# A decoder layer on eight cores: the first step's projections in plain fp32, low parts of weights moved to GpSimd, the context's maximum in pieces, and a reordered chain before the experts

## What was changed

The normalised columns of the first batch are copied once in plain fp32 and split from there; the key and the two query units of step 0 and the values of batch 0 multiply plain fp32 columns by the weights as they were loaded, without splitting. The weights are loaded straight into the memory in which their low part will stand, so the staging buffers and their waits are gone, and each piece has semaphores of its own. The low parts of wq0 and wv move from VectorE to GpSimd, wo0's and wv's to later turns. The output product has a second PSUM bank from step 12 on, and the order of the loads, the number of warm-up and bridge products, the place of the small additions before the inverse roots, the context's maximum and its scaling change. Before the experts the cross product moves between the two column products, two copies go, and each chunk's gate product is made one chunk earlier.

```diff
-WARM_START, WARM_NORMED, WARM_KEY = 3, 2, 1
-BRIDGE_KEY, BRIDGE_QUERY, BRIDGE_TURN, BRIDGE_PROBS, BRIDGE_ROWS, BRIDGE_SCORES = 1, 4, 4, 2, 2, 0
+WARM_START, WARM_NORMED = 8, 1
+BRIDGE_KEY, BRIDGE_QUERY, BRIDGE_TURN, BRIDGE_PROBS, BRIDGE_ROWS, BRIDGE_SCORES = 3, 4, 4, 3, 3, 3
+OWN_BANK_FROM = 12
...
+        def o_bank(s, blk):
+            return own_o_ps if blk and s >= OWN_BANK_FROM else o_ps[:]
...
                 def load_piece(name):
-                    if split_no[name] >= STAGES:
-                        sp.wait_ge(weight_lo, split_no[name] - STAGES + 1)
-                    sp.dma_start(stage[:, split_no[name] % STAGES, :], src).then_inc(piece_loaded[n], 16)
+                    sp.dma_start(w_raw(name), src).then_inc(piece_loaded[piece_no[name]], 16)
...
-                for b in range(1, B):
-                    load_x(b)
-                for name in split_order[2:4]:
-                    load_piece(name)
+                load_piece("wq1")
+                load_piece("wv")
+                load_x(1)
+                load_piece("wq2")
+                load_piece("wq3")
                 sp.dma_start(ctx_raw[:], ctx_in).then_inc(ctx_loaded, 16)
...
-                for name in split_order[4:]:
+                for name in OUTS:
                     load_piece(name)
-                sp.wait_ge(weight_lo, len(PIECES))
+                for b in range(2, B):
+                    load_x(b)
...
+                def plain_proj(kind, t, bank):
+                    name = {"K": "wk", "V": "wv", "Q": "wq0"}[kind]
+                    w = w_raw(name).rearrange("p (a n) -> p a n", a=CC)
+                    pe.wait_ge(plain_ready, TPB)
+                    pe.wait_ge(piece_loaded[piece_no[name]], 16)
+                    if kind == "V":
+                        for cc in range(CC):
+                            last = nc.tensor.matmul(bank, xnt_plain[:, cc, t * P:(t + 1) * P], w[:, cc, :],
+                                                    start=cc == 0, stop=cc == CC - 1)
+                    else:
+                        for j in range(1 if kind == "K" else 2):
+                            ds = slice((2 * t + j) * D, (2 * t + j + 1) * D)
+                            for cc in range(CC):
+                                last = nc.tensor.matmul(bank[:, j * T:(j + 1) * T], w[:, cc, ds], xnt_plain[:, cc, :],
+                                                        start=cc == 0, stop=cc == CC - 1)
+                    last.then_inc(proj_full, 1)
...
# values: the second half of the steps from 12 on no longer waits for the first half's low part
-                    wait(pe, o_lo_done, 2 * s + blk)
+                    wait(pe, o_lo_done, 2 * s + (blk if s <= OWN_BANK_FROM else blk - 1))
...
# TensorE, before the experts
-                for cc in range(CC):
+                def columns(cc):
                     for n in range(CC):
                         last = nc.tensor.matmul(x3_ps[:, cc, :], ctx_c[:, n, cc * P:(cc + 1) * P], xqt[:, n, :], ...)
-                last.then_inc(x3_full, 1)
+                columns(0)
                 pe.wait_ge(xqt16_done, 1)
                 for cc in range(CC):
                     last = nc.tensor.matmul(cross_ps, xqt16[:, cc, :], ctx_q[:, cc, :], ...)
                 last.then_inc(cross_full, 1)
+                columns(1).then_inc(x3_full, 1)
...
                 for c in range(CHUNKS + 2):
                     if c < CHUNKS:
-                        if c:
-                            hidden(c, GATE, gate_ps, silu_done, gate_full)
                         hidden(c, UP, up_ps, h_ready, up_full)
+                    if c + 1 < CHUNKS:
+                        hidden(c + 1, GATE, gate_ps, silu_done, gate_full)
                     if 1 <= c <= CHUNKS:
                         turn(c - 1)
...
# ScalarE, start and turns
-                split_piece("wq0")
+                act.wait_ge(plain_ready, TPB)
+                nc.scalar.activation(xnt_hi[:], xnt_plain[:], ACT.Copy).then_inc(first_high, 1)
                 key(0)
+                split_piece("wq1")
                 query(0, 0)
-                split_piece("wq1")
                 query(0, 1)
                 key(1)
-                split_piece("wv")
...
-                split_piece("wo0")
+                split_piece("wq0")
...
+                    if turn == 2:
+                        split_piece("wo0")
+                    if turn == 1:
+                        split_piece("wv")
...
+                    if turn == CTX_AFTER - 1:
+                        ctx_multiply()
...
# VectorE, start and turns
+                dve.wait_ge(first_high, 1)
+                lower(xnt_lo[:], xnt_plain[:], xnt_hi[:]).then_inc(first_low, 1)
+                dve.wait_ge(proj_full, unit_no[("K", 0, 0)] + 1)
                 lower_piece("wk")
-                normed(0, 0)
-                normed(0, 1)
-                lower_piece("wq0")
                 key(0)
                 query(0, 0)
                 rotate_key(0)
+                query(0, 1)
                 lower_piece("wq1")
-                query(0, 1)
                 key(1)
                 rotate_query(0, 0)
-                lower_piece("wv")
                 rotate_query(0, 1)
...
-                    if turn == 5:
-                        ctx_largest()
+                    if turn in (3, 4):
+                        ctx_largest(turn - 3)
+                    if turn in (4, 5):
+                        ctx_largest(turn - 2)
...
-                chain(nc.vector.tensor_copy(logits_sb[:], logits_ps))
-                chain(nc.vector.max(top8[:], logits_sb[:]))
+                chain(nc.vector.max(top8[:], logits_ps))
...
-                chain(nc.vector.tensor_copy(top_no[:], top_at[:, 0:TOP_K]))
...
# GpSimd
-                lower_piece("wo0")
+                lower_piece("wq0")
...
+                    if turn == 1:
+                        lower_piece("wv")
-                    if 3 <= turn <= 5:
+                    if 2 <= turn <= 5:
                         lower_piece(f"wo{turn - 2}")
...
+                    chain(nc.gpsimd.tensor_scalar(var_two[:, ts], mean_var_two[:, ts, 1], LN_EPS, None, ALU.add))
```

More of the change, by code:

```diff
@@ L107, in bass_decoder_layer @@
     unit_no = {u: n for n, u in enumerate(projection_units())}
-    act_no = {u: n for n, u in enumerate([u for u in projection_units() if u[0] not in "AO"])}
+    act_no = {u: n for n, u in enumerate([u for u in projection_units() if u[0] not in "AO" and u[:2] != ("X", 0)])}
     PROJ = ["wk", "wq0", "wv", "wq1", "wq2", "wq3"]
@@ L113, in bass_decoder_layer @@
     piece_no = {name: n for n, name in enumerate(PIECES)}
-    split_order = ["wk", "wq0", "wq1", "wv", "wq2", "wo0", "wq3", "wo1", "wo2", "wo3"]
-    split_no = {name: n for n, name in enumerate(split_order)}
     GATE, UP, DOWN = 0, 1, 2
@@ L182, in bass_decoder_layer @@
         ctx = ExitStack()
-        stage = sb(ctx, "stage", [P, STAGES, 1024], F32)
         ctx_raw = sb(ctx, "ctx_raw", [P, B, CC * C], F32)
         ctx_tmp = sb(ctx, "ctx_tmp", [P, CC * C], F32)
+        xnt_plain = sb(ctx, "xnt_plain", [P, CC, T], F32)
         ctx.close()
@@ L194, in bass_decoder_layer @@
         proj_hi = sb(ctx, "proj_hi", [P, len(PROJ), 1024], F32R)
+        plain = ExitStack()
+        proj_raw = sb(plain, "proj_raw", [P, len(PROJ), 1024], F32)
+        plain.close()
         proj_lo = sb(ctx, "proj_lo", [P, len(PROJ), 1024], F32R)
@@ L206, in bass_decoder_layer @@
         out_hi = sb(ctx, "out_hi", [P, len(OUTS), 1024], F32R)
+        plain = ExitStack()
+        out_raw = sb(plain, "out_raw", [P, len(OUTS), 1024], F32)
+        plain.close()
         out_lo = sb(ctx, "out_lo", [P, len(OUTS), 1024], F32R)
@@ L314, in bass_decoder_layer @@
         xn_ready = sem("xn_ready")
-        weight_hi = sem("weight_hi")
-        weight_lo = sem("weight_lo")
+        plain_ready = sem("plain_ready")
+        first_high = sem("first_high")
+        first_low = sem("first_low")
+        piece_high = [sem(f"piece_high{n}") for n in range(len(PIECES))]
+        piece_low = [sem(f"piece_low{n}") for n in range(len(PIECES))]
         proj_full = sem("proj_full")
@@ L410, in w_flat, with freed, w_raw @@
             return (proj_hi, proj_lo)[part][:, PROJ.index(name), :]
+        def freed(u):
+            return u + 1 - TPB
+        def w_raw(name):
+            return out_raw[:, OUTS.index(name), :] if name[1] == "o" else proj_raw[:, PROJ.index(name), :]
         def high_chunk(c):
@@ L508, in proj @@
                     bank = proj_ps[:, u % 2, :]
-                    wait(pe, proj_free, u - 1)
+                    wait(pe, proj_free, freed(u - 2))
+                    if kind in "KQV" and which == 0:
+                        plain_proj(kind, t, bank)
+                        return
                     if kind == "X":
@@ L521, in proj @@
                     name = {"K": "wk", "V": "wv"}.get(kind, f"wq{which % HK}")
-                    pe.wait_ge(proj_free, unit_no[("X", b, TPB - 1)] + 1)
```

(72 more changed lines are left out.)

40 lines of the change are left out of this document (18 added, 22 removed).

## What the kernel has to compute

```python
# x, ctx: (4, 256, 256), fp32
x = x + attn(layernorm(x))
x = x + xattn(layernorm(x), ctx)
x = x + ffn(layernorm(x))

def attn(x):                     # 16 heads of 128 for queries, 4 for keys and values
    q, k, v = x @ q_kernel, x @ k_kernel, x @ v_kernel
    q, k = rope(q), rope(k)
    # a block of 128 queries sees its own block and the one before it, with a banded mask
    probs = softmax(mask(q @ k.T / sqrt(128)))
    return (probs @ v) @ out_kernel

def xattn(x, w):                 # both quantised to fp8 (e4m3) by the largest |value| of the whole tensor
    return fp8_dq(x) @ fp8_dq(w) + bias          # batch by batch

def ffn(x):                      # 32 experts of width 96, 4 chosen for each token
    rw, sel = top_k(softmax(x @ router_w.T), 4)
    rw = rw / sum(rw)
    return sum(weight(e) * ((silu(x @ gate_w[e].T) * (x @ up_w[e].T)) @ down_w[e].T) for e in range(32))
```

## The kernel as it stood

| | |
|---|---|
| time, median of 3 runs | 283.04 us (282.28 to 283.56) |
| profiled execution, its time | 283.11 us |
| its span, slowest core | 281.3 us (cores 279.5 to 281.3) |
| granted TensorE clock | 0.994 to 1.000 of full |
| TensorE busy | 260.2 us (92%) |
| VectorE busy | 242.4 us (86%) |
| ScalarE busy | 219.2 us (78%) |
| GpSimd busy | 192.8 us (69%) |
| share of the chain that ended last | TensorE 64%, VectorE 20%, ScalarE 8% |

### Profiler output for the unedited kernel

How to read it: one execution, slowest core, us unless ns; L and a number is a source line. 1 busy time by engine, 2 the same in 40 slices (tenths; PEclk the granted TensorE clock), 3 DMA queues, 4 the chain that set the end, 5 groups by cost and what they waited for, 6 DMA issues and landing times.

```text
span 281.3 us, 5730 instructions; the slowest of 8 cores (279.5 to 281.3 us)
## 1 busy us (share of the span) xinstructions
PE 260.2 (92%) x1847; PEld 237.7 (84%) x1847; DVE 242.4 (86%) x660; ACT 219.2 (78%) x566; POOL 192.8 (69%) x161
## 2 busy tenths in 40 slices
PE   5587789899999989999989999999999999999996
PEld 2376578798999979999989998999999988778995
DVE  0749979999999899889998898979998789768983
ACT  1377689999998979697789897989888979447631
POOL 0038669956699968759776578668486859719980
DMA  6887312000020000000000003600049100491000
GB/s 115 288 217 223 87 66 75 2 0 3 1 78 0 0 2 1 2 1 0 2 1 2 0 3 97 242 0 2 0 140 325 43 2 0 131 317 58 1 3 19
DMA packets 4637, 17.96 MB, mean 64 GB/s; under 512 B 768, under 2 KB 1664, under 8 KB 3456
## 3 DMA queue, kind: packets, MB, share of 16 engines
q1 hardware_dynamic: 4608, 17.60, 20.3%
HBM read 17.47 MB, written 0.13 MB: 63 GB/s over the span
## 4 chain that ended last, share of the span: by engine, by line
PE 64%; DVE 20%; ACT 8%; issue 5%; DMA 2%; POOL 0%; DVEq 0%; ACTq 0%; POOLq 0%
PE proj_ps L501 17%; PE acc_ps L501 12%; PE o_ps L501 9%; PE score_ps L501 6%; PE pt_ps L567 5%; PE score_ps L554 3%; ACT probs L919 3%; DVE q_rot L1156 2%; DMA x_res<-x_in 2%; PE gate_ps L501 2%; PE up_ps L501 2%; PE acc L797 2%; DVE q_rot L1139 2%; ACT swap L863 2%; DVE pt_lo L1113 2%
## 5 line engine op out<-in xcount | busy, mean ns | idle before, releaser
L919 ACT ACTIVATE probs<-probs,row_max 128x128 f32<-128x128 f32 (+1 forms) x128 | 57.2, 450 | 7.2 <-DVE row_max L1175 6.4
L1625 POOL TENSOR_TENSOR probs<-probs,row_inv 128x512 f32<-128x512 f32 (+1 forms) x32 | 49.1, 1534 | 9.0 <-DVE row_inv L1198 9.0
L1598 POOL TENSOR_TENSOR swap<-swap,sin_sb 128x512 f32<-128x512 f32 x32 | 45.4, 1417 | 8.0 <-ACT swap L864 7.8
L501 PE MATMUL proj_ps<-xnt_hi,proj_hi 128*128 128x256 f32 x160 | 47.7, 298 | 3.1 <-DVE q_rot L1139 1.1
L501 PE MATMUL proj_ps<-xnt_hi,proj_lo 128*128 128x256 f32 x160 | 45.2, 283 | 0.0
L501 PE MATMUL proj_ps<-xnt_lo,proj_hi 128*128 128x256 f32 x160 | 45.2, 283 | 0.0
L1156 DVE TENSOR_TENSOR q_rot<-q_rot,swap 128x512 f32<-128x512 f32 x32 | 38.1, 1190 | 0.1
L501 PEld LDWEIGHTS proj_ps<-xnt_hi,proj_hi 128*128 128x128 f32 x160 | 30.7, 192 | 5.3 <-DVE q_rot L1139 1.9
L501 PE MATMUL acc_ps<-out_hi,o_hi 128*128 128x256 f32 x120 | 33.8, 282 | 0.0
L501 PE MATMUL acc_ps<-out_lo,o_hi 128*128 128x256 f32 x120 | 33.5, 279 | 0.0
L501 PE MATMUL acc_ps<-out_hi,o_lo 128*128 128x256 f32 x120 | 33.5, 279 | 0.0
(11 more groups left out here) (279 smaller groups left out, 825.0 us busy)
## 6 DMA issues: line engine op xcount, KB each, us to landing
raw_middle<-expert_in SPq DMA_DIRECT2D x3, 1152.0 KB, 11.5
raw_end<-expert_in SPq DMA_DIRECT2D x3, 1152.0 KB, 13.0
raw_early<-expert_in SPq DMA_DIRECT2D x2, 1152.0 KB, 9.3
stage<-wq_in SPq DMA_DIRECT2D x4, 512.0 KB, 5.6
stage<-wo_in SPq DMA_DIRECT2D x4, 512.0 KB, 4.3
x_res<-x_in SPq DMA_DIRECT2D x4, 256.0 KB, 7.1
ctx_raw<-ctx_in SPq DMA_DIRECT2D x1, 1024.0 KB, 8.6
stage<-wk_in SPq DMA_DIRECT2D x1, 512.0 KB, 8.4
```

The source lines that it names most:

```text
L501: last = nc.tensor.matmul(dst, a, b_, start=start and n == 0, stop=stop and n == 2, skip_group_check=skip)
L919: last = nc.scalar.activation(p, p, ACT.Exp, bias=row_max[:, s % 2, h, blk:blk + 1], scale=-1.0, accum_out=row_sum[:, s % 2, h, blk:blk + 1])
L1598: nc.gpsimd.tensor_tensor(v, v, sin_sb[:].unsqueeze(1).to_broadcast([P, 2, T]), ALU.mult).then_inc(rope_sin, 1)
L1625: nc.gpsimd.tensor_tensor(p, p, inv, ALU.mult).then_inc(prob_norm, 1)
```

## Forecast, written ahead of the run

TensorE was taken to set the pace from about 56 us, leaving savings only outside that stage: 283.04 - 1.8 (start) - 1.0 (end) - 0.7 (context and bank) = 279.5 us, range 277.2 to 281.9.

## Timing with the edit

Run time went down by 1.1%.

The changed kernel takes 280.53 us (median), the kernel before 283.02 us in the same comparison; the ratio is 0.9886, with a 95% interval of 0.9849 to 0.9924.

The account below looks back on a forecast made before the run.

Parts of the forecast that it names:

- the context and the second output bank: Context's maximum in pieces and second output bank in the last four steps: about 0.7 us together, from TensorE's idle time.
- 1.8 us remains: At the start: first scores about 3 us earlier, 1.2 us of that eaten by added work, leaving a 1.8 us saving.
- The lead of the first scores: At the start: plain fp32 and less VectorE splitting bring the first scores about 3 us earlier.
- What is given back: GpSimd's splits of wv and wo0, ScalarE's two high parts and added bridges eat 1.2 us of the start's 3.
- the strongest way to no gain: Two pieces on full GpSimd delay normalised probabilities and TensorE by 4.8 us, giving 283.1 us; within 0.5% had chance 0.13.
- The added bridges: Added bridge products are TensorE work too, counted within the 1.2 us eaten from the start's 3 us.
- TensorE setting the pace: From about 56 us TensorE is busy 43.93 of 44.00 us, so only time outside that stage can be saved.
- The end: Second chunk's gate product fills TensorE's 0.58 us wait, and two 0.2 us copies leave VectorE's chain: about 1.0 us together.
- The forecast's microsecond for more passes: At the start, plain fp32 costs TensorE about a microsecond for more passes, in a stage where it idles.

## Review

### Why the prediction was right in its time and wrong in its parts

**The time.** I forecast 279.5 us (277.2 to 281.9), faster. It is 280.53 us against 283.02. The parts that make up this gain are not those of the forecast's sum: the start, put at 1.8 us, gave nothing, and the context and the second output bank, put at 0.7 us together, gave 2.40. That these two errors, of 1.8 and 1.7 us, cancelled is luck.

**The main cause.** The gain comes from VectorE's long operations for the context (its maximum and its scaling before it is quantised), from the second PSUM bank for the output product and from the order before the experts, not from the start. With all of these undone and only the new start left, the kernel took 283.66 us, ratio to before 1.0018 (0.9999 to 1.0038): nothing. With the context's operations alone put back it took 282.05 us, 1.5 us over the changed kernel, and the stretch from step 4 to step 8 grew by 1.57 us in the mean of the eight cores (steps are counted here by ScalarE's copies of the transposed probabilities, which mark the same place of the work in every kernel). These two kernels differ only in the bank and in the order before the experts, and between them the stretch from step 8 to the middle of step 15 took 83.54 against 82.71 us, and from there to the end 49.18 against 48.24: the bank is worth 0.83 us, as the order acts only later, and the order 0.94.

**The start: "1.8 us remains" is the step that failed.** It had two halves, both mis-sized.

- The lead of the first scores, put at 3 us, was 1.77 us (33.50 to 31.73 us from the first transposed columns to the first transposed block of probabilities; 2.05 to 2.42 us in the four other kernels that are alike up to there). On the clock the first scores began at 23.58 us in the mean of the cores instead of 24.68. The key did begin 1.70 us earlier, counted from the columns, but ScalarE now splits wq1 ahead of the first query's swap, and on core 3 it stood 2.01 us until wq1 had landed. I had looked at which engine the work moved to and not at its order on ScalarE. With the split put behind the two queries the stretch took 30.54 us, a lead of 2.96: the 3 us were there but for this wait.
- What is given back, put at 1.2 us, was 2.03 us. It is read from the first block of step 0 to the last of step 4, 58.26 us before and 60.29 after. The largest piece is ScalarE's high part of wv in turn 1: without wv's split, with GpSimd's parts already cut, the distance of the first two transposed blocks fell from 7.64 to 6.70 us, before the change it was 6.69. GpSimd's parts of wv and wo0, which I had called the strongest way to no gain at 4.8 us, cost about 0.3 us by themselves (with them cut, the last block of step 2 and the first of step 3 stand 3.12 us apart instead of 3.41). The added bridges cost nothing that shows: with the old numbers the stretch took 60.35 us, with the new 60.29. About 0.25 us is a meeting of VectorE and GpSimd on four of the eight cores, told in the last section. About 0.55 us (58.81 us without all these parts against 58.26) stays open: 0.32 of it lies between the first two blocks of step 1, where ScalarE's high part of wo0 now stands (at 51.51 us, between blocks at 51.03 and 58.20, on core 3 of the kernel without wv's split), 0.21 between steps 2 and 3. That part of wo0 is a candidate, and leaving it out was not tried.

That both ScalarE and GpSimd were full between 42 and 56 us had been noted in the forecast; the full engine that mattered was ScalarE (13.79 of 14.00 us), not GpSimd (13.53).

**The context and the bank: forecast 0.7 us together, measured 1.57 and 0.83.** I sized both from TensorE's idle time between 215 and 245 us, but the context's maximum and scaling stand at 99.5 and 142 us, where the forecast had TensorE setting the pace and nothing to save, from a row that ends at 100 us. There the trace of before had TensorE waiting 1.23 us behind a VectorE reduction of 2.27 us, and two scaling operations on VectorE of which the changed kernel leaves it one. The next row, of 45 us in which TensorE was 97% busy, hid it:

```profile
100.00:145.00 45.00, 43.77 (x333) 41.21 (x332) 43.05 (x125) 36.19 (x102) 34.28 (x31) 1.00 0.00 1
```

```profile
99.52 2.27 DVE L1320 TENSOR_REDUCE amax_row<-ctx_raw 128x1 f32<-128x2048 f32 x1
101.83 0.80 DVE L1322 COPY ctx_amax_wide<-amax_row 128x128 f32<-128x128 f32 x1
...
104.43 0.44 PE L515 MATMUL proj_ps<-ident,xn 128*128 128x128 f32 x2 [1.23 <-DVE q_rot L1139]
```

The first row is busy time of TensorE, its weight loads, VectorE, ScalarE and GpSimd in the window, the others are VectorE's and TensorE's timelines in turn 5, all of the kernel before, core 3. What the maximum and the scaling are worth apart was not measured.

**The end: forecast 1.0 us, and the order before the experts gave it.** From the transposition of the row maximum to the last operation core 3 took 34.80 us before (243.90 to 278.70) and 33.83 after (241.63 to 275.46), 0.97 us less, and 1.01 us less in the mean of the cores. The gate product of the second chunk fills TensorE's wait, as forecast, and the moved column product itself gains about 0.2 us. But ahead of it, between the middle of step 15 and this transposition, 0.35 us is lost, from 14.25 to 14.60 us in the mean, and the kernel with only the new start left, which has one bank, loses the same. The small addition before the inverse root moved from VectorE to GpSimd, where it stands behind the low parts of the experts, and those end 0.16 us later than before, counted from the middle of step 15; this fits the loss, and was not tried alone. GpSimd's and VectorE's timelines of the kernel before, core 3:

```profile
240.88 1.84 POOL L437 TENSOR_TENSOR low_middle<-raw_middle,high_rotated 128x768 fp32r<-128x768 f32 x1
242.83 0.69 POOL L1646 TENSOR_TENSOR rstd_two<-var_two,minus_half 128x2 f32<-128x2 f32 x1
...
242.13 0.62 DVE L1268 TENSOR_SCALAR var_two<-mean_var_two 128x2 f32<-128x2 f32 x1
```

and the chain of waits of the changed kernel, core 3:

```profile
232.47 7.81 POOL low_middle L450 x4
240.28 0.19 POOL var_two L1704
...
240.55 0.72 POOL rstd_two L1705
...
241.63 0.34 PE small_ps L780
```

With the second bank TensorE's last output product ends another 0.74 us earlier against step 15, and that is lost: GpSimd's low parts end 13.25 us after the middle of step 15 with two banks and 13.24 with one (the new start alone), and the transposition waits for them through the addition and the inverse root. On core 3 TensorE was through at 240.30 us with its warm-up products and waited 1.33 us; before, it was through at 243.65 and waited 0.25.

**Plain fp32 on TensorE.** The forecast's microsecond for more passes, in a stage where TensorE idles, cost nothing that shows beside the wait for wq1; with the split of wq1 put later, ScalarE waited 1.49 us for TensorE's plain products on core 3. A unit of the values took 1.82 us plain in the changed kernel (28.43 us to the next scores at 30.25) and 1.49 us split in the kernel before (30.14 to 31.63). The Trainium skill, page "FP8 and Floating Point Precision", section "TensorE Precision Notes", counts four passes for true fp32, against the three products of the split; the ratio here, 1.22, leans the same way and is a little under four thirds.

### What to carry to other kernels

A lead at the start of a pipeline lasts only as far as the first turn that is full on some engine; look at the order of work on each engine there, as the busy share does not tell what a moved operation costs: here a copy of 1.05 us in ScalarE's full turn cost 0.94 us, and two subtractions of 2.4 us on GpSimd, nearly as busy, 0.3 us together. Search a stretch in which TensorE is 97% busy for single long operations on another engine: cutting one reduction of 2.3 us into four, and moving half of a scaling off VectorE, gave 1.57 us together, where rebuilding the start gave nothing. And follow the loads when staging is removed: ScalarE, which splits a piece "early", waited 2.01 us for it here in front of everything queued behind.

### What was not expected of the hardware

The stretch from 0.0 to 4.2 has two lengths in the changed kernel, near 60.0 and near 60.55 us, on different cores of one execution (with the old bridge numbers: 60.05 on core 3, 60.52 on core 0); 0.0 to 4.2 is from the first transposed block of probabilities of step 0 to the last of step 4. They go with one VectorE sum, which took 1.14 us on the one and 2.36 us on the other. So it is on all 24 cores of the changed kernel, of that with the old bridge numbers and of that with wq1 split later: 13 long stretches with a sum of 2.34 to 2.38 us, 11 short ones with 1.14 to 1.16. GpSimd's and VectorE's timelines there, first of core 3 with the old bridge numbers:

```profile
89.01 2.40 POOL L1643 TENSOR_TENSOR out_lo<-out_raw,out_hi 128x1024 fp32r<-128x1024 f32 x1
91.37 2.34 POOL L1683 TENSOR_TENSOR probs<-probs,row_inv 128x1024 f32<-128x1024 f32 x1
...
90.81 1.14 DVE L1217 TENSOR_TENSOR q_rot<-q_rot,swap 128x512 f32<-128x512 f32 x1
```

and of core 0 of the same run:

```profile
89.23 2.39 POOL L1643 TENSOR_TENSOR out_lo<-out_raw,out_hi 128x1024 fp32r<-128x1024 f32 x1
91.58 1.90 POOL L1683 TENSOR_TENSOR probs<-probs,row_inv 128x1024 f32<-128x1024 f32 x1
...
91.67 2.36 DVE L1217 TENSOR_TENSOR q_rot<-q_rot,swap 128x512 f32<-128x512 f32 x1
```

On core 3 the sum was there while the low part still ran and ended 0.54 us after it (91.95 against 91.41), and the probabilities took 2.34 us. On core 0 it came at 91.67 us, just after the probabilities had begun, and ended 0.55 us after them (94.03 against 93.48). A few tenths of a microsecond in arrival decide who waits. The Trainium skill, page "SBUF — State Buffer", section "Who interferes with whom", says that a VectorE instruction with two inputs in SBUF contends with a GpSimd instruction that reads SBUF, that the port pair they share is an exclusive lock, and that the order of issue decides which of them blocks; the rows of both cores agree. That this meeting makes the two lengths is read from these rows and was not tested by itself.

The loads, too, spread more than expected over the cores: the first columns were transposed between 7.85 and 10.58 us before and between 8.69 and 10.37 us after, and in the changed kernel ScalarE began wq1's high part between 13.42 and 14.80 us. In the kernels with the changed start that split wq1 first, the first stretch goes with this wait, from 30.40 us with a wait of 0.22 us to 33.04 us with one of 3.07, and so does everything behind it.
